# A three-stage decoder layer: FFN weights split once and gathered from DRAM, projections and FFN attention as streams of their own

**Profiler page.** The page is one execution under the profiler, slowest core; times in us unless marked ns, Lnnn a source line. Parts: engine busy times, 40 slices in busy tenths (PEclk is TensorE's granted clock), DMA queues, the critical chain, the costliest instruction groups (busy, mean ns, idle before and its releaser), DMA issues.

```text
span 2481.9 us, 55703 instructions
## 1 busy us (share of the span) xinstructions
PE 2238.2 (90%) x20672; PEld 1867.6 (75%) x20672; DVE 1881.2 (76%) x4586; ACT 1425.1 (57%) x4586; POOL 721.8 (29%) x1069
## 2 busy tenths in 40 slices
PE   5888999999999999999999999999999999999874
PEld 4677777877778787777787777878777778777753
DVE  4567788777788877788877778887778888777753
ACT  4445665556566556566655656655665665565632
POOL 2112233322223322223332322332322233222321
PEclk9989999999999999999999999999999999999976
DMA  4010111221011112011121101121211112210111
GB/s 118 18 44 22 48 35 53 52 52 43 28 44 44 52 52 52 27 43 40 47 53 52 44 27 49 39 52 52 52 35 35 44 44 52 53 45 17 44 26 43
DMA packets 267472, 109.94 MB, mean 44 GB/s; under 512 B 215234, under 2 KB 248258, under 8 KB 267202
## 3 DMA queue, kind: packets, MB, share of 16 engines
q1 hardware_dynamic: 258498, 89.61, 14.6%
q10 hardware_dynamic: 8704, 16.78, 1.8%
HBM read 89.57 MB, written 16.78 MB: 43 GB/s over the span
## 4 chain that ended last, share of the span: by engine, by line
PE 50%; DVE 22%; ACT 13%; issue 4%; SPq 4%; POOL 4%; DMA 2%; POOLq 0%; ACTq 0%; DVEq 0%
PE ps_g L672 37%; PE ps_g L680 11%; ACT p_a L1025 4%; SPq L648 3%; PE ps_s L672 2%; DVE x_tok L1368 2%; DVE neg_max L1312 2%; DMA y_out<-in_L_ffn_Wv 2%; DVE qk_rot L1298 2%; ACT p_all L1025 1%; POOL qk_rot L1653 1%; DVE qk L1305 1%; ACT x_t_hi L1033 1%; ACT ctx_t L1121 1%; POOL h_ssq L1686 1%
## 5 line engine op out<-in xcount | busy, mean ns | idle before, releaser
L1025 ACT ACTIVATE p_a<-ps_s,neg_max 128x128 f32<-128x128 f32 (+1 forms) x1024 | 415.9, 441 | 59.7 <-DVE neg_max L1312 59.7
L672 PE MATMUL ps_g<-x_t_hi,wqkv_hi 128*128 128x256 f32 x1024 | 294.9, 288 | 13.4 <-DVE x_t_lo L1288 13.2
L672 PE MATMUL ps_g<-x_t_lo,wqkv_hi 128*128 128x256 f32 x1024 | 288.4, 282 | 0.0
L672 PE MATMUL ps_g<-x_t_hi,wqkv_lo 128*128 128x256 f32 x1024 | 288.2, 281 | 0.0
L1312 DVE TENSOR_REDUCE neg_max<-ps_s 128x2 f32<-128x256 f32 (+1 forms) x512 | 256.2, 542 | 4.3 <-PE ps_s L672 3.5
L1741 POOL TENSOR_SCALAR p_all<-p_all,f_rec,g_bc 128x256 f32<-128x256 f32 x256 | 143.9, 571 | 359.9 <-DVE f_rec L1559 359.9
L680 PE MATMUL ps_g<-const,p_a 128*128 128x128 f32 x1536 | 224.7, 282 | 14.2 <-ACT p_t L1076 9.1
L1653 POOL TENSOR_TENSOR qk_rot<-qk_rot,const 128x512 f32<-128x512 f32 x128 | 163.7, 1279 | 247.5 <-DVE qk_rot L1298 246.8
L1025 ACT ACTIVATION_READ_ACCUMULATOR p_a<-ps_s,neg_max 128x1 f32 x1024 | 233.1, 228 | 0.0
L680 PEld LDWEIGHTS ps_g<-const,p_a 128*128 128x128 f32 x1536 | 171.2, 142 | 57.1 <-ACT p_t L1076 30.8
L672 PEld LDWEIGHTS ps_g<-x_t_hi,wqkv_hi 128*128 128x128 f32 x1024 | 196.4, 192 | 14.7 <-issue 13.5
(11 more groups left out here) (203 smaller groups left out, 6374.7 us busy)
## 6 DMA issues: line engine op xcount, KB each, us to landing
x_tok<-in_x SPq DMA_DIRECT2D x32, 512.0 KB, 3.6
ctx<-in_ctx SPq DMA_DIRECT2D x64, 256.0 KB, 3.4
p_all<-in_L_ffn_Wq SPq DMA_DIRECT2D x128, 128.0 KB, 2.6
pt_all<-in_L_ffn_Wk SPq DMA_DIRECT2D x128, 128.0 KB, 3.0
y_out<-in_L_ffn_Wv SPq DMA_DIRECT2D x128, 128.0 KB, 3.1
out<-y_out ACTq DMA_DIRECT2D x32, 512.0 KB, 2.8
x<-in_L_attn_Wqkv SPq DMA_DIRECT2D x2, 512.0 KB, 9.7
p_all<-in_L_attn_Wqkv SPq DMA_DIRECT2D x1, 512.0 KB, 6.7
```

Of the source, the lines that this page charges most:

```text
L672: return nc.tensor.matmul(o, l, r, start=first, stop=last)
L1025: return nc.scalar.activation(o, i, f, **kw)
```

**Timings so far.**

| what | before |
|---|---|
| time, median of 3 | 2482.75 us |
| span of the profiled execution | 2481.9 us |
| PE / PEld busy | 2238.2 (90%) / 1867.6 us (75%) |
| DVE / ACT / POOL busy | 1881.2 (76%) / 1425.1 (57%) / 721.8 us (29%) |
| matmuls | 20672 |
| chain that ended last, by engine | PE 50%, DVE 22%, ACT 13%, issue 4%, SPq 4%, POOL 4%, DMA 2% |
| longest waits of PE from 496 to 1984 us | ACT ctx_t L1121 32.7 us in 40 waits; DVE p_t L1341 21.0 us in 21 |
| HBM read / written | 89.57 / 16.78 MB |

**Task.**

```python
# x, ctx: (32, 256, 512)
# a: causal attention, 16 heads of 32, window 256, rotary q and k
x = layernorm(x + softmax(mask(rope(q) @ rope(k).T / sqrt(32))) @ v @ Wout)      # q, k, v = x @ Wqkv
# b: mLSTM, 4 heads of 128: q = x, k = v = ctx; gates from (q, k, v)
x = layernorm(x + rms(mlstm(x, ctx, ctx, igate, fgate)) * (1 + rms_scale))
# c: routed attention heads: of 16 heads of 64, each batch takes its own 4
dist = softmax(mean(x @ Wr + br, axis=1)); top = top_k(dist, 4); g = gates of top
Qk, Kk, Vk = (g * (x @ W[:, top] + b[top]) for W, b in ((Wq, bq), (Wk, bk), (Wv, bv)))
x = layernorm(x + softmax(Qk @ Kk.T / 8) @ Vk @ Wo + bo)
```

**Patch.** Stream a loses the projections of x to a stream d, and c loses the FFN attention to a stream f; a stream e on SyncE, ScalarE and VectorE runs once. In it the weights of all 16 heads are loaded in four rounds, split into high and low, and stored to a DRAM tensor `w_heads`, one contiguous row of 1542 floats per head and partition, biases at its end. Per batch SyncE gathers four heads of `w_heads` straight into `w_sel`, in two pairs, with the biases. x1 is made in place in `x_tok`, x2 + bo, the sum of the FFN and the output in place in two buffers of `x2`; `att_t` has its own tile, and `att_f` now lies in `x_t`. A quad's maxima are made of two instructions for four heads, the reciprocals of the sums are written wide by VectorE, and they are transposed into a turn and a bank of the ring of their own (`r0` to `r3`). The empty turns are gone, turns are finer, each stream has its own semaphores, and the lists and the banks are new (`NFD` = 4 batches in `FILL` and `DRAIN` as before).

```diff
 FILL / ORDER / DRAIN:
-    "tensor": ( "cabaabcabbbbcbaabcbcbb..." ),
+    "tensor": ( "acaaaccaffaffaaaaaaaffaafaaaafabfaddaaabdccdddddcbdbddbabcddddbabdddbbddbbddbbccbbaaabccccccbabaaafaddddcaa" ),
...
-    att_t = x_t
-    y_a = x_tok
-    x1 = sb("x1", [P, TT, D])
+    att_t = halves("att_t", [P, KT, T])
-    x2 = sb("x2", [P, TT, D])
+    x2 = [sb(f"x2_{i}", [P, TT, D]) for i in range(2)]
-    w_sel = halves("w_sel", [P, KT, 3, KF, DF])
+    w_sel = sb("w_sel", [P, KF // 2, KT, 3, 2, 2 * DF], F32R)
+    w_heads = nc.dram_tensor("w_heads", (HF, P, W_ROW), F32, kind="Internal").ap()
-    att_f = [h[:, 0:2, :] for h in x2_t]
+    att_f = [h[:, 0:2, :] for h in x_t]
...
 sync:
+        def setup():
+            sp.wait_ge(wout_wo_split.sem, REST)
+            for r in range(ROUNDS):
+                for j, w in enumerate((wq, wk, wv)):
+                    if r:
+                        sp.wait_ge(*wf_split(0, 3 * (r - 1) + j + 1))
+                    engine.dma_start(w_raw[j], col(w)[:, :, r * KF * DF:(r + 1) * KF * DF].rearrange("p k (m n) -> p k m n", m=KF // 2)).then_inc(wf_raw[j].sem, 16)
+                    yield
+                if r:
+                    store(r - 1)
+                    yield
+            store(ROUNDS - 1)
+            yield
+        def store(r):
+            sp.wait_ge(*wf_split(0, 3 * (r + 1)))
+            sp.wait_ge(*wf_bias(0, 2 * r + 2))
+            for k in range(KF):
+                engine.dma_start(w_heads[r * KF + k, :, 0:W_BIAS].rearrange("p (n d) -> p n d", d=DF), w_head(k)).then_inc(wf_stored.sem, 16)
...
-            picks = [engine.value_load(r_idx[0:1, k:k + 1], min_val=0, max_val=HF - 1) * DF for k in range(KF)]
-            for j in range(3):
-                for k in range(KF):
-                    engine.dma_start(w_raw[j][:, :, k, :], col((wq, wk, wv)[j])[:, :, bass.ds(picks[k], DF)]).then_inc(w_loaded[j].sem, 16)
+            picks = [engine.value_load(r_idx[0:1, k:k + 1], min_val=0, max_val=HF - 1) for k in range(KF)]
+            for pair in range(KF // 2):
+                for k in (2 * pair, 2 * pair + 1):
+                    engine.dma_start(w_head(k), w_heads[bass.ds(picks[k], 1), :, 0:W_BIAS].rearrange("h p (n d) -> p (h n) d", d=DF)).then_inc(w_loaded[pair].sem, 16)
+                if pair == 0:
+                    for k in range(KF):
+                        engine.dma_start(b_head[:, k:k + 1, :], w_heads[bass.ds(picks[k], 1), :, W_BIAS:].rearrange("h p n -> p h n")).then_inc(b_loaded.sem, 16)
...
 scalar:
-            for j in range(3):
-                act.wait_ge(*w_loaded[j](b))
-                nc.scalar.copy(w_sel[0][:, :, j], w_raw[j]).then_inc(w_hi.sem)
-                nc.scalar.copy(r_wide, p_rec[u % 2].unsqueeze(3).to_broadcast([P, TT, 4, DA])).then_inc(r_widened.sem)
...
 vector:
-            for j in range(3):
-                dve.wait_ge(*w_hi(b, j + 1))
-                v.tensor_tensor(w_sel[1][:, :, j], w_raw[j], w_sel[0][:, :, j].bitcast(F32), ALU.subtract).then_inc(w_split.sem)
-                v.reciprocal(p_rec[u % 2], p_sum[u % 2]).then_inc(p_recip.sem)
+                v.reciprocal(p_rec, p_sum[u % 2].unsqueeze(3).to_broadcast([P, TT, 4, DA])).then_inc(p_recip.sem)
...
+        in_turns("vector", {"a": attention, "b": cross, "c": ffn, "d": projections, "f": ffn_attention}, setup)
```

More of the change, by code:

```diff
@@ L230, in build @@
     v_a = sb("v_a", [P, TT, D])
-    neg_max = [sb(f"neg_max{i}", [P, 2, TT]) for i in range(2)]
+    neg_max = [sb(f"neg_max{i}", [P, 4, TT]) for i in range(2)]
     p_sum = [sb(f"p_sum{i}", [P, TT, 4]) for i in range(2)]
-    p_rec = [sb(f"p_rec{i}", [P, TT, 4]) for i in range(2)]
-    r_wide = sb("r_wide", [P, TT, 4, DA])
+    p_rec = sb("p_rec", [P, TT, 4, DA])
     r_bc = sb("r_bc", [P, T])
@@ L579, in in_turns, with quad_turns @@
-    def in_turns(engine, stages):
+    def quad_turns(u):
+        return [f"turn{4 * u + i}" for i in range(4)]
+    FILLED = {
+        "d": ["x0", "x1", "qk0", "v0", "v1", "qk1", "qk2", "qk3"],
+        "a": [n for u in range(QUADS) for n in quad_turns(u)[:2] + [f"r{u}"] + quad_turns(u)[2:] + [f"att{u}"]] + ["out0", "out1"],
[3 rows of a table added]
+    }
+    BY_ACT = {
+        "d": ["v0", "v1"],
+        "a": [n for u in range(QUADS) for n in (f"turn{4 * u}", f"r{u}", f"turn{4 * u + 2}")],
+        "b": ["ctx0", "ctx1", "xone0", "xone1", "gate_t", "decay0", "decay1", "h0", "h1", "h2", "h3"],
+        "c": ["vf"],
+        "f": ["fs0", "fs1", "fturn1", "fs2", "fs3", "fturn3"],
+    }
@@ new lines, in build @@
+    BY_DVE = {
+        "d": ["x0", "x1", "qk0", "qk1", "qk2", "qk3"],
+        "a": [n for u in range(QUADS) for n in quad_turns(u)[1::2] + [f"att{u}"]] + ["out0", "out1"],
+        "b": ["gate", "cum", "a_row", "m_col", "c0", "c1", "c2", "c3"],
+        "c": ["xtwo0", "xtwo1", "logit", "g", "q", "k"],
+        "f": ["fturn0", "fatt0", "fturn2", "fatt1", "wo0", "wo1"],
+    }
+    filled = {s: count(f"bank_filled_{s}", len(FILLED[s])) for s in "abcdf"}
+    act_emptied = {s: count(f"bank_emptied_by_act_{s}", len(BY_ACT[s])) for s in "abcdf"}
@@ new lines, in build, with freed @@
+    dve_emptied = {s: count(f"bank_emptied_by_dve_{s}", len(BY_DVE[s])) for s in "abcdf"}
+    bank = {n: ps_g[int(i)] for n, i in BANKS.items()}
+    full = {(n, b): filled[s](b, i + 1) for s in "abcdf" for i, n in enumerate(FILLED[s]) for b in range(NB)}
+    empty = {(n, b): done[s](b, i + 1) for names, done in ((BY_ACT, act_emptied), (BY_DVE, dve_emptied)) for s in "abcdf" for i, n in enumerate(names[s]) for b in range(NB)}
+    last_user = {}
+    def freed(site, b):
+        before = last_user.get(BANKS[site], (filled["d"].sem, 0))
+        last_user[BANKS[site]] = empty[site, b]
+        return before
@@ L582, in stream @@
                 yield from stages[n](b)
-        live = {n: stream(n) for n in "abc"}
+        live = {n: stream(n) for n in stages}
+        if setup:
+            live["e"] = setup()
         for n in FILL[engine] + ORDER[engine] * STEADY + DRAIN[engine]:
@@ L663, in sync @@
                 engine.dma_start(dst, src).then_inc(setup_loaded.sem, 16)
-        in_turns("sync", {"a": stage_a, "b": stage_b, "c": stage_c})
+        in_turns("sync", {"b": cross, "c": ffn, "d": projections}, setup)
         sp.wait_ge(*out_stored(NB - 1))
@@ L719, in values, with attention @@
                     if k == KT - 1:
-                        done.then_inc(filled.sem)
-                    if k % 2:
-                        yield
-                yield
+                        done.then_inc(filled["d"].sem)
+                    yield
+            yield from rotary(0)
+            yield from values(0)
+            yield from values(1)
+            yield from rotary(1)
+            yield from rotary(2)
+            yield from rotary(3)
+        def attention(b):
             def projected(t, first, last):
@@ L768, in stage_a @@
-                        yield
+                        done.then_inc(filled["a"].sem)
                         yield
                     if p % 2 == 0:
+                        pe.wait_ge(*p_recip(b, u + 1))
+                        pe.wait_ge(*freed(f"r{u}", b))
+                        for t in range(TT):
+                            done = tr(bank[f"r{u}"][:, t * P:(t + 1) * P], p_rec[:, t].rearrange("p h n -> p (h n)"), eye)
+                        done.then_inc(filled["a"].sem)
                         yield
-                yield
@@ L915, in stage_c @@
                     done = mm(o[0:1, 0:HF], x_sum[:, t, k:k + 1], wr_s[:, k, :], t + k == 0, t + k == KT)
-            done.then_inc(filled.sem)
-            for _ in range(5):
-                yield
-            o = bank[("g",), b]
+            done.then_inc(filled["c"].sem)
+            yield
+            o = bank["g"]
             pe.wait_ge(*routed(b, 11))
-            pe.wait_ge(*freed[("g",), b])
-            mm(o[:, 0:2 * KF], c["one"].to_broadcast([P, P]), r_g, True, True).then_inc(filled.sem)
@@ L924, in stage_c @@
-            for _ in range(5):
-                yield
+            pe.wait_ge(*freed("g", b))
+            mm(o[:, 0:2 * KF], c["one"].to_broadcast([P, P]), r_g, True, True).then_inc(filled["c"].sem)
+            yield
             for j, site in enumerate(("q", "k")):
-                o = bank[(site,), b]
-                pe.wait_ge(*w_split(b, j + 1))
-                pe.wait_ge(*freed[(site,), b])
+                o = bank[site]
                 for m in range(2):
+                    pe.wait_ge(*w_loaded[m](b))
+                    if not m:
+                        pe.wait_ge(*freed(site, b))
@@ L943, in stage_c @@
+                        if m == 1 and k == KT - 1:
+                            done.then_inc(filled["c"].sem)
+                        if k % 2:
+                            yield
+            o = bank["vf"]
+            pe.wait_ge(*freed("vf", b))
             for t in range(TT):
                 for k in range(KT):
```

(216 more changed lines are left out.)

1117 lines of the change are left out of this document (275 added, 842 removed), and 14 rows, old and new, of tables (BANKS, FILLED).

**After the run.** The edit cost 6.1% of the run time.

The changed kernel takes 2633.49 us (median of 4, 2630.13 to 2637.57), the kernel before 2482.18 us beside it: ratio 1.0608, 95% interval 1.0593 to 1.0623. It is slower by 151 us, outside the stated range. The profiled execution has a span of 2633.3 us.

What follows compares the result with a forecast made beforehand. TensorE was taken to bound the middle, idling 4.7 of 73.1 us a batch; half regained, 2.2 us in some 29 batches, gave 64 us off, with DMA costs mostly hidden and the ends unchanged: 2420 us, range 2360 to 2490.

Steps and rivals of the forecast that it cites:

- The store of the split weights: In the setup, writing the split weights once, 49152 pieces: about 69 us in four serial rounds, little of it showing.
- The gather: In each batch, twice the bytes in 256 B pieces: an estimated 17 us instead of 9, hidden in 73 us.
- The 3.6 us less for VectorE in a batch: On VectorE, splits dropped: about 3.6 us less a batch, part given back by a reciprocal 32 times wider.
- Half of TensorE's idle to go: In the batches, TensorE fills gaps through finer turns and separate streams: 2.2 us in each of some 29, 64 us.
- the ends: First and last 62 us, TensorE busy 34.31 and 29.04 us: claimed to stay roughly as they are.
- The slower case: Rounds and gather hold ScalarE's and SyncE's lists: 50 us at start, 1 us a batch, about 2560 us; chance 0.19.

**Why the prediction was wrong.**

**The main cause.** The weights that were split once are stored to DRAM and gathered back in pieces of 256 B, because a head's row is cut into 24 stretches in `w_sel`. With the same bytes in rows of 12 KB, and nothing else repaired, the kernel took 2494.73 instead of 2633.49 us, 139 us less. The second cause is the reciprocal made 32 times wider: with a small one and a copy the kernel took 52 us less, and with the long rows already there 95 us less (2399.27 against 2494.73 us; 100 us by their ratios to the kernel before). With both costs out the kernel is 3.6% faster than before the change. This bounds what the pieces cost and is no finished repair: a row of 12 KB holds a fixed pair of heads, and the runs with long rows take the same two pairs in every batch, where the routing picks any four of 16. A layout with long pieces for routed heads was not tried.

**The store of the split weights, put at about 69 us in four serial rounds of which little should show: this failed twice.** The price was that of a piece in the DMA queue of the kernel before, nearly all loads, 22 ns of one of 16 DMA engines, and issuing was put at nothing. Stored pieces cost far more. With only the stores made long, the time of DMA queue q1 falls from 35.3% of 16 x 2633.3 us to 28.7% of 16 x 2584.2 us, 3006 us for 48256 packets less: 62 ns a piece is an estimate from these pages, and it is a floor, since the long rows took time too. A round's stores, with the store of the biases behind them, keep ScalarE's next cast waiting until 40.8 us after the first issue, where the forecast makes 17 us a round. And the rounds are not hidden, since they are turns in the lists of ScalarE and SyncE: ScalarE stood 62.9 us in front of three casts, TensorE waited up to 26.0 us at once behind it, and the kernel came to its 1704th matmul 86 us late. With the stores alone in long rows 1691 matmuls were done at 248 us, against 1110, and 1704 before the change.

The Trainium skill, "DMA: Bandwidth & Descriptors", section Specifications, gives 512 B as the least transfer for line rate, as a smaller one is read, modified and written. The stores here agree that 256 B are too little: of the four of a round, 768 KB each, one takes 22.5 us from issue to landing (median), of its two in rows of 12 KB, with the same bytes in all, 8.5 us. A gathered load of 768 KB in the same short pieces takes 7.8 us, so it is the stores above all that pay for them. Why a piece is slow, no run here shows.

**The gather, put at 17 us a batch instead of 9 and hidden in a batch of 73 us: the size was about right, "hidden" was not.** From the first issue of one gather to the first matmul on its second pair of heads were 18.6 us (1086.69 to 1105.31 us). That this is so near 17 us is in part luck: the second pair was issued only after 8.7 us, 5.54 of them spent on the loads of the biases between the pairs, a term that the sum does not have, and then took 9.3 us. And a transfer is not hidden because the batch is longer than it: it lies between the routing and the projection of q, and the list puts that projection's turn at a fixed place. The first pair was there in time; the second came 1.1 us late on average, and as every engine goes in a fixed order, every later turn moved with it. With the rows long the second pair was issued 2.75 us after the first, the wait was gone, and the batch fell from 75.8 to 74.4 us; with fixed heads and one round of the split instead of four, where the gather starts 2.4 us earlier, it fell to 74.5 us, with the pieces as short as ever. So the short pieces cost a batch its time only because that slack was missing. Whether the loads of the biases, put behind the second pair, would give it back was not tried.

**The 3.6 us less for VectorE in a batch, of which the wider reciprocal should give a part back: this term had the wrong sign.** The reciprocal went from 195 ns (128x8) to 1744 ns (128x256), 6.2 us in each batch; VectorE's busy time in a batch rose from 58.3 to 61.7 us (1187.07 and 1210.83 us over 20.4 and 19.6 batches). The row of the small reciprocal stood at 195 ns in the trace of before, and its wide price could not be read from ScalarE's copies of that shape, which take about 415 ns. TensorE then waited 42.9 us from 496 to 1984 us for the wide reciprocals; with the small reciprocal and its copy 3.7 us.

The Trainium skill, "VectorE: DVE Perf Modes", section First, the fixed hardware budget, says that a reciprocal runs as an iterated divide with a repeat count of 8. The trace agrees in kind: 248 more columns cost 1549 ns, 6.2 ns each, while VectorE's copy of 128x256 from the small result took 426 ns in the median.

**Half of TensorE's idle to go, 64 us in all: there, but smaller, and covered.** With both costs out TensorE idled 2.85 us a batch (59.4 us in 20.8 batches) where it had idled 4.57 us, 38% less and not half. The distance from one batch to the next fell from 73.1 to 71.7 us, some 39 us in the 28 rounds of `ORDER`. That this kernel took 2399.27 us, near the 2420 us forecast, is therefore in part luck. Much of its gain came at the ends, which were forecast to stay as they are: it is 27 us ahead of the kernel before at the 3886th matmul (469 against 496 us), 53 us at the 17042nd (1931 against 1984 us) and 88 us at the end of the profiled executions. So the new order is not what made the changed kernel slow; which of the streams, the two buffers and the lists gives the gain was not tried. In the kernel as changed it was buried.

**The slower case was named, 2560 us from rounds and gather that hold the lists.** Its mechanism is what happened at the start, which cost some 90 us where it named 50, and, with 1.4 us in place of 1 us a batch, in the steady part. It lacked the reciprocal, and 19% was too little for it.

**What to carry to other kernels.**

Before data is split once and kept in DRAM, look at how long one contiguous piece is on both sides, and price a store by a store, not by a load: a layout made for the matmul's operand may cut a row into pieces of 256 B. A transfer or a setup is hidden only if the turn that needs it comes later in the fixed lists than it lands; ask for the slack at that turn, not for the length of the batch, and look at what is issued on the same queue in front of it. And a broadcast belongs on the cheap operation: widen the result with a copy rather than compute the slow function on copies of its input.

**What the runs showed that was not expected.**

- The savings are more than additive: one round of the split with fixed heads saved 118 us and the small reciprocal 52 us, both together 205 us. With the small reciprocal alone TensorE's wait for the gather grew from 22.7 to 29.4 us from 496 to 1984 us: a fixed order goes at the pace of the latest turn in each batch, and taking one late turn away shows the next.
- SyncE needs 2.4 us to read four routed heads out of SBUF before it can issue the gather (1084.28 to 1086.69 us); with fixed addresses 0.02 us.
- A copy on VectorE of 128x8 to 128x256 took 293 ns at least, 426 ns in the median and 1237 ns at most in the run with the small reciprocal alone. Why it spreads so was not tried.
